# Probabilities times values with the values stationary in column strips, in a three-stage decoder layer

## The edit

- Probabilities stay in float32 and are the moving operand of a float32 product; the values of a head, 32 columns wide with zeros in half of them (`vpad`), are stationary. Each product writes 32 PSUM partitions (a strip), four strips to a bank's 128 columns, two heads of 16 features to a strip. The result comes out transposed, features on the partitions.
- The same products are made once more with ones in place of the values (`ones_pad`), so that the sum of a head's probabilities stands beside each of its features; the reciprocal goes over 128 x 256 elements instead of 128 x 16.
- The float16 copies of the probabilities and their remainders, the remainders of the values, and the transposes of the attention rows go away. Probabilities have eight slots instead of four. The remainder of the attention rows is formed by GpSimd, from SBUF.
- Parts of the rounding of the feed-forward weights (UP 0, TAILS 0 to 2, DOWN 0 and 2) move from VectorE to GpSimd; GATE 0 and 2 stay on VectorE. The mean of x is taken off by ACT (`centre_x`).
- The lists of all engines and the assignment of banks (`USES`) are drawn up anew; the list of score uses is as before.

The core of the diff, without the lists:

```diff
@@ -209,13 +208,12 @@
         ctxT = [sb(f"ctxT{n}", [P, 2, KT, P], F16) for n in range(2)]
         khl = {s: [sb(f"khl_{s}{n}", [P, 2, 2, P], F16) for n in range(2)] for s in "AB"}
         qm = {s: [sb(f"qm_{s}{n}", [P, 2, 2, 2, P], F16) for n in range(2)] for s in "AB"}
-        vaug = {s: [sb(f"vaug_{s}{n}", [P, 2, H, VW], F16) for n in range(2)] for s in "AB"}
+        vpad = {s: [sb(f"vpad_{s}{n}", [P, H * 32]) for n in range(2)] for s in "AB"}
+        ones_pad = sb("ones_pad", [P, 3 * DH])
         negmax = {s: [sb(f"negmax_{s}{n}", [P, NB, 32], BF16) for n in range(2)] for s in "AB"}
         mT = {s: [sb(f"mT_{s}{n}", [P, P], BF16) for n in range(2)] for s in "AB"}
-        probs = sb("probs", [P, 4, HB * P])
-        probs_hi = sb("probs_hi", [P, 4, HB * P], F16)
-        probs_lo = sb("probs_lo", [P, 4, HB * P], F16)
-        rsum = {s: [sb(f"rsum_{s}{n}", [P, H]) for n in range(2)] for s in "AB"}
+        probs = sb("probs", [P, SLOTS, HB * P])
+        rsum = {s: sb(f"rsum_{s}", [P, D]) for s in "AB"}
         att = {s: [sb(f"att_{s}{n}", [P, D]) for n in range(2)] for s in "AB"}
         attT = {s: [sb(f"attT_{s}{n}", [P, 2, KT, P], F16) for n in range(2)] for s in "AB"}
         xqy = sb("xqy", [P, D])
...
@@ -458,13 +457,12 @@
                 nc.gpsimd.tensor_tensor(split[s, w][:, 1, :, :], raw[s, w][:, :, :], split[s, w][:, 0, :, :], ALU.subtract)\
                     .then_inc(sem(f"w{n}_lo"), 1)
 
-            def probabilities_lo(b, s, p):
-                k = units_before(b, s, p)
-                pool.wait_ge(sem("probs_hi"), k + 1)
-                if k >= NB:
-                    pool.wait_ge(sem("pv_done"), k - NB + 1)
-                nc.gpsimd.tensor_tensor(probs_lo[:, p, :], probs[:, p, :], probs_hi[:, p, :],
-                                        ALU.subtract).then_inc(sem("probs_lo"), 1)
+            def low_rows(b, s, name):
+
+                pool.wait_ge(sem(f"{name}_attT_hi"), b + 1)
+                nc.gpsimd.tensor_tensor(attT[s][b % 2][:, 1].rearrange("p k t -> p (k t)"), att[s][b % 2][:, :],
+                                        attT[s][b % 2][:, 0].rearrange("p k t -> p (k t)"), ALU.subtract)\
+                    .then_inc(sem(f"{name}_attT_lo"), 1)
 
             def round_x(b, part):
                 round_units("xq", b, xqy[:, :], xc[:, :], xq[:, :], xscaled, part, (("C", "xqT"),) if b else ())
...
+            def centre_x(b):
+
+                if b:
+                    act.wait_ge(sem("xq_done"), b)
+                act.wait_ge(sem("C_nmean"), b + 1)
+                nc.scalar.activation(xqy[:, :], x2[:, b, :], ACT.Identity, bias=nmean["C"][b][:, 0:1]).then_inc(sem("C_xn"), 1)
+
             def constant_of_square(name, n, v, c):
...
                 act.wait_ge(sem(f"work{n}_full"), work_filled(b, (s, "v")) + 1)
-                nc.scalar.activation(vaug[OF[s]][b % 2][:, 0, :, 0:DH], work[n][:, 0:D].rearrange("p (h w) -> p h w", w=DH),
-                                     ACT.Copy, scale=1.0 / WS).then_inc(sem(f"{s}_v_hi"), 1)
+                nc.scalar.activation(vpad[OF[s]][b % 2].rearrange("p (h w) -> p h w", w=32)[:, :, 0:DH],
+                                     work[n][:, 0:D].rearrange("p (h w) -> p h w", w=DH),
+                                     ACT.Copy, scale=1.0 / WS).then_inc(sem(f"work{n}_free"), 1)
 
             def take_mT(b, s):
                 n = work_of(b, (s, "mT"))
...
-                if k >= NB:
-                    act.wait_ge(sem("probs_lo"), k - NB + 1)
-                nc.scalar.activation(probs[:, p, :], score[p], ACT.Exp).then_inc(sem("probs"), 1)
-
-            def leading_probs(b, s, p):
-                k = units_before(b, s, p)
-                act.wait_ge(sem("probs"), k + 1)
-                if k >= NB:
-                    act.wait_ge(sem("pv_done"), k - NB + 1)
-                nc.scalar.activation(probs_hi[:, p, :], probs[:, p, :], ACT.Copy).then_inc(sem("probs_hi"), 1)
+                if k >= SLOTS:
+                    act.wait_ge(sem("pv_done"), (k - SLOTS) // 2 + 1)
+                nc.scalar.activation(probs[:, k % SLOTS, :], score[p], ACT.Exp).then_inc(sem("probs"), 1)
+
+            def leading_rows(b, s, name):
+
+                n = work_of(b, (s, "pv"))
+                act.wait_ge(sem(f"work{n}_free"), work_used(b, (s, "pv")) + 1)
+                if b >= 2:
+                    act.wait_ge(sem(f"work{work_of(b - 2, (name, 'proj'))}_full"), work_filled(b - 2, (name, "proj")) + 1)
+                nc.scalar.activation(attT[s][b % 2][:, 0].rearrange("p k t -> p (k t)"), att[s][b % 2][:, :], ACT.Copy)\
+                    .then_inc(sem(f"{name}_attT_hi"), 1)
 
             def normalise_L(b):
                 normalise("L", b, xn[b % 2][:, :], xt[:, b, :])
...
-            def rest_v(b, s):
-                n = work_of(b, (s, "v"))
-                dve.wait_ge(sem(f"{s}_v_hi"), b + 1)
-                nc.vector.scalar_tensor_tensor(vaug[OF[s]][b % 2][:, 1, :, 0:DH], work[n][:, 0:D].rearrange("p (h w) -> p h w", w=DH),
-                                               1.0 / WS, vaug[OF[s]][b % 2][:, 0, :, 0:DH], ALU.mult, ALU.subtract)\
-                    .then_inc(sem(f"work{n}_free"), 1)
-
             def rest_q(b, s):
                 n = work_of(b, (s, "q"))
...
             def divide_by_sum(b, s):
-                dve.wait_ge(sem("pv_done"), NB * (pv_used(b, s) + 1))
+                dve.wait_ge(sem("pv_done"), 2 * (pv_used(b, s) + 1))
                 n = work_of(b, (s, "pv"))
-                heads = work[n][:, 0:H * VW].rearrange("p (h w) -> p h w", w=VW)
-                nc.vector.reciprocal(rsum[s][b % 2][:, :], heads[:, :, DH]).then_inc(sem(f"{s}_rsum"), 1)
+                nc.vector.reciprocal(rsum[s][:, :], work[n][:, D:2 * D]).then_inc(sem(f"{s}_rsum"), 1)
                 dve.wait_ge(sem(f"{s}_rsum"), b + 1)
-                nc.vector.tensor_tensor(att[s][b % 2][:, :].rearrange("p (h w) -> p h w", w=DH), heads[:, :, 0:DH],
-                                        rsum[s][b % 2][:, :].unsqueeze(2).to_broadcast([P, H, DH]), ALU.mult)\
-                    .then_inc(sem(f"work{n}_free"), 1)
+                if b >= 2:
+                    dve.wait_ge(sem({"A": "A_attT_lo", "B": "C_attT_lo"}[s]), b - 1)
+                nc.vector.tensor_tensor(att[s][b % 2][:, :], work[n][:, 0:D], rsum[s][:, :], ALU.mult).then_inc(sem(f"work{n}_free"), 1)
 
             def prepare_masks():
 
...
@@ -1459,9 +1351,6 @@
             def L_xnT(b):
                 rest(b, ("L", "xnT"), lambda x: xnT["A"][b % 2][:, x])
 
-            def L_v(b):
...
+            def remainder_there(b, source):
+
+                if source[1] == "attT":
+                    pe.wait_ge(sem(f"{source[0]}_attT_lo"), b + 1)
+                else:
+                    taken(b, source)
+
             def token_major(b, use, w, src, source, bias=None):
                 bank, full = opened(b, use)
                 if bias is not None:
...
-            def probs_times_v(b, s, p):
-                bank = opened(b, (s, "pv"))[0] if p == 0 else work[work_of(b, (s, "pv"))]
-                pe.wait_ge(sem("probs_hi"), units_before(b, s, p) + 1)
-                for h in range(HB):
-                    head = HB * p + h
-                    for vx in range(2):
-                        nc.tensor.matmul(bank[:, head * VW:(head + 1) * VW], probs_hi[:, p, h * P:(h + 1) * P],
-                                         vaug[s][b % 2][:, vx, head, :], start=(head + vx == 0), stop=False)
-
-            def remainder_times_v(b, s, p):
-                bank = work[work_of(b, (s, "pv"))]
-                pe.wait_ge(sem("probs_lo"), units_before(b, s, p) + 1)
-                for h in range(HB):
-                    head = HB * p + h
-                    last = nc.tensor.matmul(bank[:, head * VW:(head + 1) * VW], probs_lo[:, p, h * P:(h + 1) * P],
-                                            vaug[s][b % 2][:, 0, head, :], start=False, stop=(head == H - 1))
+            def probs_times_v(b, s, t):
+
+                bank = opened(b, (s, "pv"))[0] if t == 0 else work[work_of(b, (s, "pv"))]
+                if t == 0:
+                    pe.wait_ge(sem("ones_pad"), 3)
+                for weights in (vpad[s][b % 2], None):
+                    c0 = t * P + (0 if weights is not None else D)
+                    for e in range(2):
+                        for p in (2 * t, 2 * t + 1):
+                            k = units_before(b, s, p)
+                            pe.wait_ge(sem("probs"), k + 1)
+                            for c in range(2):
+                                h, strip = 2 * c + e, 2 * (p % 2) + c
+                                first = 32 * (HB * p + h) - DH * e
+                                columns = weights[:, first:first + 32] if weights is not None else ones_pad[:, DH * (1 - e):DH * (1 - e) + 32]
+                                last = nc.tensor.matmul(bank[32 * strip:32 * strip + 32, c0:c0 + P], columns,
```

(299 more changed lines are left out.)

938 lines of the change are left out of this document (325 added, 613 removed), and 32 rows, old and new, of the table USES.

## The computation

```python
x = x + self_attention(layernorm(x))            # 16 heads of 16, causal, T5 bias
x = x + cross_attention(layernorm(x), ctx, mask)  # 16 heads of 16
x = x + ffn_fp4(layernorm(x))                   # 256 -> 704 -> 256

# in both attentions, per head
att = softmax(scores, axis=-1)
y = einsum('bhts,bhsd->bhtd', att, v)           # then y @ W_proj

# in the feed-forward part, for x, h and the three weights
scale = max(max|block of 16| / 6, 1e-12)
q = grid[searchsorted(mid, |x / scale|)] * sign(x) * scale
out = einsum('bsk,nk->bsn', xq, wq)
```

## Baseline

| | before |
|---|---|
| time, median of 3 runs | 253.2 us (252.67 to 254.56) |
| the profiled execution's own time | 252.78 us |
| its span on the slowest core | 251.0 us |
| spans of the 8 cores | 248.7 to 251.0 us |
| TensorE busy | 215.9 us, 86%, 3138 matmuls |
| VectorE busy | 206.0 us, 82% |
| ACT busy | 180.7 us, 72% |
| GpSimd busy | 180.3 us, 72% |
| TensorE, probabilities times values, B | leading 10.0 us, remainder 7.6 us |
| chain of waits | TensorE 43%, VectorE 25%, ACT 11%, issue 8%, GpSimd 4% |
| ACT, rounding the probabilities to float16 | 64 times, 39.5 us |
| GpSimd, remainders of the probabilities | 64 times, 76.5 us |
| remainders of the values, VectorE | 16 times, 6.7 us |
| remainders of the transposed attention rows, VectorE | 16 times, 6.6 us |
| mean of x taken off, VectorE | 8 times, 3.9 us |

### Profiler output for the unedited kernel

How to read it: one execution, slowest core, us unless ns; L and a number is a source line. 1 busy time by engine, 2 the same in 40 slices (tenths; PEclk the granted TensorE clock), 3 DMA queues, 4 the chain that set the end, 5 groups by cost and what they waited for, 6 DMA issues and landing times.

```text
span 251.0 us, 8001 instructions; the slowest of 8 cores (248.7 to 251.0 us)
## 1 busy us (share of the span) xinstructions
PE 215.9 (86%) x3138; PEld 153.9 (61%) x3146; DVE 206.0 (82%) x455; ACT 180.7 (72%) x404; POOL 180.3 (72%) x239
## 2 busy tenths in 40 slices
PE   0496789998799999999998999999999859987984
PEld 0372656665577676576776578787665536755662
DVE  1489969999989985997799966788897897868684
ACT  2799679998988878786859579794877827542430
POOL 8444779969759795839874979978789777781600
PEclk9999799999999999999999999999999799999999
DMA  5999900000000000000000000000000000000001
GB/s 96 228 233 309 268 32 1 4 3 3 0 3 4 3 3 0 4 3 0 4 24 4 0 3 4 21 4 24 3 3 0 3 0 4 26 21 0 3 21 42
DMA packets 8635, 8.81 MB, mean 35 GB/s; under 512 B 979, under 2 KB 7700, under 8 KB 8598
## 3 DMA queue, kind: packets, MB, share of 16 engines
q1 hardware_dynamic: 8598, 8.30, 12.2%
HBM read 7.25 MB, written 1.05 MB: 33 GB/s over the span
## 4 chain that ended last, share of the span: by engine, by line
PE 43%; DVE 25%; ACT 11%; issue 8%; POOL 4%; DMA 4%; SPq 3%; POOLq 1%; ACTq 0%; DVEq 0%
PE work L1986 5%; DVE negmax_A L1369 4%; DMA mlp<-w_gate 4%; PE work L1884 3%; PE work L2010 3%; PE score L1947 3%; ACT probs L771 3%; PE work L1958 3%; PE work L1990 3%; DVE negmax_B L1369 3%; PE work L1848 2%; PE work L1996 2%; PE work L1867 2%; PE score L1908 2%; PE work L2015 2%
## 5 line engine op out<-in xcount | busy, mean ns | idle before, releaser
L466 POOL TENSOR_TENSOR probs_lo<-probs,probs_hi 128x512 f16<-128x512 f32 x64 | 76.5, 1208 | 18.5 <-ACT probs_hi L778 18.4
L778 ACT ACTIVATE probs_hi<-probs 128x512 f16<-128x512 f32 x64 | 39.5, 639 | 1.5 <-PE work L1966 1.3
L771 ACT ACTIVATE probs<-score 128x512 f32<-128x512 f32 x64 | 36.2, 604 | 5.4 <-PE score L1947 4.7
L1986 PE MATMUL work<-wgu,xqT 128*128 128x512 f16 (+1 forms) x84 | 20.1, 361 | 0.6 <-DVE wd L1320 0.4
L1369 DVE TENSOR_REDUCE negmax_A<-score 128x8 bf16<-128x1024 f32 x16 | 19.0, 1215 | 1.3 <-PE score L1917 1.3
L1369 DVE TENSOR_REDUCE negmax_B<-score 128x8 bf16<-128x1024 f32 x16 | 19.4, 1215 | 0.6 <-PE score L1917 0.6
L425 POOL TENSOR_TENSOR mlp<-mlp 128x704 f32<-128x704 f32 x7 | 11.7, 1678 | 7.6 <-ACT mlp L711 7.6
L730 ACT ACTIVATE hqT<-work 128x512 f16<-128x512 f32 (+1 forms) x16 | 7.7, 488 | 13.1 <-PE work L1996 12.4
L1926 PE MATMUL score<-biasT,ident 128*128 128x512 f16 x32 | 12.2, 381 | 2.3 <-DVE negmax_A L1369 2.2
L425 POOL TENSOR_TENSOR xqy<-xqy,xc 128x256 f32<-128x256 f32 x7 | 5.1, 729 | 11.4 <-DVE xc L1290 11.4
L2010 PE MATMUL work<-wd,hqT 128*128 128x256 f16 x96 | 12.0, 272 | 1.4 <-ACT hqT L730 1.4
(11 more groups left out here) (257 smaller groups left out, 711.1 us busy)
## 6 DMA issues: line engine op xcount, KB each, us to landing
out<-outt SPq DMA_DIRECT2D x8, 128.0 KB, 1.7
ctxt<-ctx SPq DMA_DIRECT2D x1, 896.0 KB, 14.3
xt<-x SPq DMA_DIRECT2D x1, 768.0 KB, 9.3
mlp<-w_down SPq DMA_DIRECT2D x1, 704.0 KB, 9.7
mlp<-w_gate SPq DMA_DIRECT2D x1, 640.0 KB, 9.2
mlp<-w_up SPq DMA_DIRECT2D x1, 640.0 KB, 10.3
raw_qk_A<-wqk_a SPq DMA_DIRECT2D x1, 512.0 KB, 5.8
raw_qk_B<-wqk_b SPq DMA_DIRECT2D x1, 512.0 KB, 10.3
```

Source lines behind the costliest of these rows:

```text
L466: nc.gpsimd.tensor_tensor(probs_lo[:, p, :], probs[:, p, :], probs_hi[:, p, :], ALU.subtract).then_inc(sem("probs_lo"), 1)
L771: nc.scalar.activation(probs[:, p, :], score[p], ACT.Exp).then_inc(sem("probs"), 1)
L778: nc.scalar.activation(probs_hi[:, p, :], probs[:, p, :], ACT.Copy).then_inc(sem("probs_hi"), 1)
L1986: nc.tensor.matmul(out2, xqT[b % 2][:, 0, k, :], wgu[:, wx, k, :, c0:c1], start=(k + wx == 0), stop=False)
```

## Forecast, written ahead of the run

The prediction took TensorE as the bound, with VectorE allowed not much more than about 10% extra. From 253.2 us it took 6 us of TensorE work and 2 us of waits, giving 245 us, range 237 to 258.

## Timing with the edit

Faster: a run takes 4.2% less time than it did.

| | before | after |
|---|---|---|
| time, median | 253.7 us (252.67 to 254.56) | 242.49 us (242.4 to 243.49) |
| ratio | | 0.958, interval 0.9532 to 0.9628 |
| the profiled span | 251.0 us | 240.6 us |
| TensorE busy, idle | 215.9, 35.1 us | 219.7, 20.9 us |
| VectorE busy | 206.0 us | 210.4 us |

The runs of before were taken beside those of after, four of each. The kernel became 4.2% faster. The page of after: the span, the busy times, the slices of TensorE, VectorE and GpSimd with TensorE's granted clock, and the chain of waits.

A forecast was written before the change was run, and what follows sets the result against it.

The forecast's parts named there:

- The step on TensorE's work: Attention products on TensorE: 128 rounds x 0.26 = 33 us plus 3 us for strips, against 42 us; gain about 6 us.
- the example of float16 row strips: Earlier TensorE products: four row strips of 256 columns took 0.14 us together, 268 ns each; column strips were expected to match.
- The step that failed: GpSimd loses 76.5 us and ACT 39.5 us; neither is the limit, so waits shorten by only 2 us.
- VectorE was to stay at about 206 us: On VectorE, about 23 us of work goes away, while reciprocals over 256 columns take 28 us instead of 4.
- The milder risk: The longer VectorE reciprocal, 1.75 us each, falls in the wait of each projection; no chance of its own, slower overall 0.20.
- The strongest way to the other side: fp32 column strips on TensorE not side by side: 105 us against 42, kernel about 310 us; slower overall had 0.20.

## Looking back

### Why the prediction was right, and where its sum was not

The forecast was 245 us (237 to 258), with a chance of 0.69 for faster; measured were 242.49 us, 0.958 of before. The direction and the range held. That the sum came within 3 us is partly luck: it counted 6 us less work of TensorE and 2 us less waiting, and measured were 3.8 us more busy time and 14.2 us less idle time, two misses in opposite directions.

- The main cause of the measured outcome is that TensorE waits less, not that it works less: its idle time fell from 35.1 to 20.9 us, 14.2 us, while its busy time went from 215.9 to 219.7. What brought it is the order of the lists and banks, drawn up for the new form. With the new form alone in the old order the kernel took 272.1 us, 19 us more than before; with the weight rounding and the centring moved as well it took 276.1; and the new order, with the same instructions on every engine, brought it from there to 242.5, 34 us less.
- This order needs the time that the new form frees on GpSimd. With GpSimd's old work put back alone (64 subtractions, 76.5 us in the kernel before), at places that were not tuned and with TensorE not waiting for the results, the new kernel took 286.4 us, and the chain of waits went from 0% to 39% on GpSimd. How much of the gain over before the freed time is worth by itself is not shown.
- The step on TensorE's work (products 33 us and 3 us for going in and out of strips, against 42: a gain of 6 us) was mis-sized. The products took 40.3 us and the gain was 1.7 us. A round of four products, one in each strip, took 40.3 / 128 = 0.315 us, not 0.26: 0.11 us more than the 0.206 us of one float32 transpose, where 0.05 had been allowed by the example of float16 row strips.
- The step that failed is that GpSimd's loss of 76.5 us and ACT's of 39.5 us would shorten waits by 2 us, since neither engine was the limit. TensorE's waits shortened by 14.2 us. The 2 us had no row behind them, and it was overlooked that an engine that runs a fixed list holds up every short step that stands behind a long one: in the run with the old work put back GpSimd was busy only 201.6 of 282.5 us, and its list still set the end. There the load also made VectorE's instructions longer, 230.1 us busy instead of 210.4; the two effects were not separated. The waits of TensorE in the trace of before gave no warning: those that GpSimd ended last sum to 1.3 us (0.8 for the h rows, 0.3 for the weights, 0.2 for the remainders), and every other wait is put down to VectorE, ACT or the issue. ACT's waits that GpSimd ended sum to 7.4 us before and 13.8 us after, so they did not shrink.
- The new order of the lists was not a term of the sum at all. Against the same form and the same moves in the old order it is worth 34 us. The old order was laid out for another set of durations, and no price of the form alone says what an order made for it gives.
- VectorE was to stay at about 206 us: 210.4 were measured, and the reciprocal at 1.75 us came out as worked out from the smaller ones (6.25 ns a column). The milder risk, that the longer reciprocal is felt in the wait of each projection, did not show in the new order: with a plain copy in its place the kernel took 242.9 us. In the old order the same exchange was worth 11.5 us (272.1 to 260.5). Moving the rounding away from VectorE paid for it: put back on VectorE with the centring, it cost 8.1 us (250.6). TensorE's busy time between 50 and 100 us fell by 4.9 us there, 3.3 of them between 50 and 75 us, where VectorE is busy 24.4 of 25 us.
- The strongest way to the other side (strips in float32 one after another, 310 us; by its own terms, 253 - 42 + 105 - 2, it is nearer 315) did not happen. 512 products fit into 40.3 us of TensorE, 79 ns each, where a float32 transpose of 128 columns took 206 ns. The Trainium skill, "TensorEngine Tiling (Array Packing)", section "Performance Considerations", names this exchange of stationary and moving operand with four column tiles for a side of 32 or less; the trace agrees in direction, by 206 / 79 = 2.6 rather than 4. The same page of the Trainium skill, section "Key Properties", says that a change of the tiling mode drains TensorE; no run here shows that price by itself.

Clock is a small part. Cores before and core 0 after, span and granted clock:

```profile
core 0: 248.7 us, clock 1.000
...
core 2: 251.0 us, clock 0.986
```

```profile
core 0: 238.6 us, clock 1.000
```

Core 0 had the full clock in both kernels and went from 248.7 to 238.6 us. The slowest core of before, at 0.986 on average, lies 2.3 us above core 0, and core 0 alone gained 10.1 of the 10.4 us between the spans, so the lower clock is a small part of the gain.

What stays open: whether the old form, with lists drawn up as carefully for it as the new ones, would be faster than 253 us. It was not tried, so the gain cannot be put down to the new form as against a better order; the places of added work in these runs were taken from traces. The two effects of GpSimd's load, steps held up in its own list and longer instructions on VectorE, were not separated.

### What to carry to other kernels

In a kernel of fixed lists the busiest engine is the limit only where no list holds up another. Price a change of form by what it frees on the engines off the path as well, by the short steps that stand behind long ones there, and in the stretch where it acts: the same cheaper reciprocal (21 us less of VectorE's work in the old order, 18 in the new) was worth 11.5 us in one order and nothing in the other. When work is moved to another engine, see in the trace whether it left: 11.6 us of work taken from VectorE lowered its busy time by 4.4 us in the old order. And do not judge a new form only by putting it into the old order: here that gave +19 us, and the same form with its own order -11 us.

### What the runs showed of the hardware

- A float32 product with 32 stationary columns and 128 moving ones cost 79 ns of TensorE (40.3 us / 512), with two records of about 275 ns each in the trace. With two products in a row in the same strip it cost 84 ns (42.8 / 512), hardly more, where I had expected 1.5 to 2.5 times as long if the order of strips mattered.
- The reciprocal on VectorE costs by the column: 253 ns for 16, 428 for 44, 1750 for 256, which is 6.25 ns for each further column.
- VectorE's instructions can become longer beside GpSimd's. The product of `xqy` and `xinv` (128x256, float32) took 0.43 us where no subtraction of GpSimd (128x512) was under way and about 1.04 us where one was; the reduction that reads `xqy` (0.41 us), the reciprocal of 16 columns (0.25 us) and the instructions that read PSUM (0.42 us for 128x256) took the same time either way.
- TensorE's granted clock fell after waits. On the slowest core of the kernel before it was 0.50 in the windows from 28 to 30 and from 198 to 200 us, which is 1.2 GHz instead of 2.4. Just before, TensorE had been busy only 0.83 of the 2 us from 24 to 26 us, and 0.50 of the 2 us from 194 to 196 us. The mean from 25 to 50 us was 0.93 there and 1.00 after. The busy share of so long a stretch does not settle it: core 1 of the kernel before was busy 20.95 of these 25 us, as long as core 2 with its 20.90, and kept 1.00. With GpSimd's old work put back the clock was 0.939 over the whole span on the slowest core, and the products with the ones took 22.2 us instead of 19.9, so a wait can cost more than its own length. The Trainium skill, "TensorE: Matmul & The Clock Gate", section "HAM oscillation — how this bites in real kernels", describes waits between stretches of work after which the clock has fallen; the rows agree in direction.
